# Message stages of a four-layer graph network: one-hots and column numbers in a bank of PSUM

### Which function is being tuned?

```python
h = jax.nn.silu(edge_scalars @ W1 * c)          # radial network of an edge
w = h @ W2 * c2                                 # 192 (layer 0: 224) weights of an edge
es, ev = h_s[edge_src], h_v[edge_src]           # gather of 64 + 3*32 numbers of a node
e0, e1 = edge_attr[:, :1], edge_attr[:, 1:4]
m_s1 = w1 * es * e0
m_s2 = w4 * jnp.einsum('eci,ei->ec', ev, e1)
m_v1 = (w2 * es)[:, :, None] * e1[:, None, :]
m_v2 = w3[:, :, None] * ev * e0[:, :, None]
...
agg = jax.ops.segment_sum(mid, edge_dst, num_segments=n)
...
x = _layernorm(x + layer(x), axis=-1)
```

### What was edited?

A bank of PSUM (`marks`, 512 float32 a partition) is added. Its first 32 columns hold the column numbers, copied there once a stage; the next 256 hold the two one-hot buffers that lay in SBUF. The comparison reads the numbers from PSUM and writes the one-hot to PSUM; the product with the harmonics, the sum for the count and the rare repeat for a group that spans more nodes read it there. With 1 bank for `hid`, 4 for `wps` and 2 for `win`, PSUM is then full. Nothing else changes.

```diff
-        oh = h.sb(name + "oh", [P, 2, TPG, NB])
+        marks = h.ps(name + "marks", [P, 512])
+        iota, oh = marks[:, 0:NB], marks[:, NB:NB + 2 * TPG * NB].rearrange("p (e t n) -> p e t n", e=2, t=TPG)
...
-        win_zero = h.sem(name + "win_zero")
+        win_zero, iota_ready = h.sem(name + "win_zero"), h.sem(name + "iota_ready")
...
                 v.memset(win[:, :, 0:W], 0.0).then_inc(win_zero, 1)
+                v.tensor_copy(iota, k.iota[:, :]).then_inc(iota_ready, 1)
+                v.wait_ge(iota_ready, 1)
...
-                        v.tensor_tensor(oh[:, e, :, :], over(k.iota[:, :], 1, TPG),
+                        v.tensor_tensor(oh[:, e, :, :], over(iota, 1, TPG),
                                         over(k.key[:, bass.ds(g * TPG, TPG)], 2, NB), ALU.is_equal).then_inc(oh_ready, 1)
...
                         v.tensor_tensor(ohy[:, e, :, :, :], over(oh[:, e, :, :], 2, 4), harmonics(g), ALU.mult)
...
-                                link(v.tensor_tensor(oh[:, o, :, :], over(k.iota[:, :], 1, TPG),
+                                link(v.tensor_tensor(oh[:, o, :, :], over(iota, 1, TPG),
                                                      over(key[:, :], 2, NB), ALU.is_equal))
```

### Where does the old version spend its time?

How to read it: one execution, slowest core, us unless ns; L and a number is a source line. 1 busy time by engine, 2 the same in 40 slices (tenths; PEclk the granted TensorE clock), 3 DMA queues, 4 the chain that set the end, 5 groups by cost and what they waited for, 6 DMA issues and landing times. The chain is left out here.

```text
span 6608.8 us, 160960 instructions
## 1 busy us (share of the span) xinstructions
PE 4893.1 (74%) x45499; PEld 3805.1 (58%) x45500; DVE 4868.5 (74%) x11098; ACT 2091.6 (32%) x6090; POOL 4327.2 (65%) x4249
## 2 busy tenths in 40 slices
PE   5666667488888888888888577766666677767765
PEld 3444445377777777777777566644444454444544
DVE  5777776488888988889888754577777756666665
ACT  1000001266666666666666400300000020000001
POOL 5777775077777777777777155277777727777771
PEclk8888888799999999999999799888888886787677
DMA  3333332133333333333333166122222212222221
GB/s 107 87 90 88 89 88 72 39 89 95 91 91 91 91 91 91 91 91 91 91 91 91 38 189 185 54 70 70 70 70 70 70 40 68 67 67 67 67 67 35
DMA packets 401393, 545.13 MB, mean 82 GB/s; under 512 B 144934, under 2 KB 283318, under 8 KB 401180
## 3 DMA queue, kind: packets, MB, share of 16 engines
q0 software_dynamic: 193920, 331.22, 20.3%
q1 hardware_dynamic: 207388, 212.84, 11.1%
HBM read 464.79 MB, written 78.90 MB: 82 GB/s over the span
## 5 line engine op out<-in xcount | busy, mean ns | idle before, releaser
L796 POOL DMA_INDIRECT e_rows<-tab,e_idx x2424 | 2385.7, 984 | 810.7 <-issue 677.1
L1063 POOL DMA_INDIRECT acc<-tabx,a_idx x1616 | 1693.1, 1048 | 864.9 <-issue 466.9
L841 PE MATMUL e_wps<-e_w,e_hidT 64*128 64x192 f32 (+1 forms) x4848 | 805.6, 467 | 922.4 <-DVE e_hidT L910 921.7
L841 PEld LDWEIGHTS e_wps<-e_w,e_hidT 64*128 64x128 f32 x4848 | 551.5, 256 | 1133.4 <-DVE e_hidT L910 1015.2
L826 PE MATMUL e_win<-e_feat,e_ohy 128*32 128x96 f32 (+1 forms) x19392 | 1061.4, 339 | 27.7 <-DVE e_feat L904 27.4
L826 PEld LDWEIGHTS e_win<-e_feat,e_ohy 128*32 128x32 f32 x19392 | 726.0, 134 | 466.1 <-issue 319.4
L895 DVE TENSOR_TENSOR e_feat<-e_wps,e_rows 128x256 f32<-128x256 f32 x606 | 257.2, 424 | 923.9 <-DMA e_rows<-tab,e_idx 893.6
L904 DVE TENSOR_TENSOR e_feat<-e_wps,e_rows 128x384 f32<-128x384 f32 (+1 forms) x1616 | 719.8, 496 | 0.0
L1126 PE MATMUL a_c<-acc,a_buffer 128*128 128x64 f32 (+1 forms) x4848 | 624.8, 272 | 122.0 <-ACT a_buffer L1104 122.0
L1126 PEld LDWEIGHTS a_c<-acc,a_buffer 128*128 128x128 f32 (+1 forms) x4848 | 590.4, 192 | 144.1 <-issue 144.1
L815 ACT ACTIVATE e_idx<-src 128x4 int32 (+1 forms) x606 | 123.5, 205 | 1686.3 <-DMA e_rows<-tab,e_idx 1666.7
(11 more groups left out here) (250 smaller groups left out, 7811.8 us busy)
## 6 DMA issues: line engine op xcount, KB each, us to landing
h_d<-a_buffer SPq DMA_DIRECT2D x202, 322.0 KB, 2.6
s_hin<-h_d SPq DMA_DIRECT2D x202, 322.0 KB
e_rows<-tab,e_idx POOLq DMA_INDIRECT x2424
e_ein<-in_e64T SPq DMA_DIRECT2D x202, 128.0 KB
acc<-tabx,a_idx POOLq DMA_INDIRECT x1616
a_ein<-in_e_h SPq DMA_DIRECT2D x202, 64.0 KB
e_ein<-in_e16T SPq DMA_DIRECT2D x202, 32.0 KB
tab<-p_rows SPq DMA_DIRECT2D x36, 160.0 KB
```

What stands on the lines that cost most here:

```text
L796: pool.indirect_dma_start(out=rows[:, s, t, :], out_offset=None, in_=k.tab0, in_offset=bass.IndirectOffsetOnAxis(ap=idx[:, s, t:t + 1], ax ...
L841: mm = pe.matmul(wps[:, e, 2 * u + j, 0:WC], hidT[half, edges], w2[half, :], start=True, stop=True)
L1063: pool.indirect_dma_start(out=rows[:, b, q, :], out_offset=None, in_=table, in_offset=bass.IndirectOffsetOnAxis(ap=idx[:, b, end, q:q + 1] ...
```

### How fast was the old version?

| | |
|---|---|
| median of 3 runs | 6607.68 us (6606.84 to 6612.67) |
| span of the profiled execution | 6608.8 us |
| VectorE busy | 4868.5 us (74%), 11098 instructions |
| GpSimd busy | 4327.2 us (65%), 4249 instructions |
| TensorE busy (matmul) | 4893.1 us (74%) |
| ScalarE busy | 2091.6 us (32%) |
| `messages`, start of first to start of last gather | 68.6 to 1112.5, 4282.1 to 5320.5, 5446.8 to 6484.8 us |

### What was predicted before the run?

The prediction took GpSimd's chain of gathers to bound the message stages. From 6608 us it took 90 us of gather time, giving 6518, rounded up to 6520 for waits; 8 times in 10 between 6505 and 6570.

### Did it help?

Run time went down by 1.3%.

The changed kernel takes 6521.93 us (median of 4 runs, 6520.66 to 6526.19) against 6608.86 us before (4 runs): ratio 0.9867, 95% interval 0.9853 to 0.9881, that is 87 us or 1.3% faster.

The account below looks back on a forecast made before the run.

Parts of the forecast that it names:

- GpSimd's chain of gathers bounds the stages, VectorE has idle time: Message stages: gathers run 0.3 us apart; VectorE waits 923.9 us in all, 1.5 us a group, so its durations are off the path.
- Two SBUF sources are what holds a gather: Message loop: GpSimd's index read is held up while VectorE reads two SBUF operands; the change leaves no such instruction.
- The reading: That two SBUF operands hold a gather: 1.16 us for one started inside the product, 0.95 for one inside L904.
- The size: 984 less the median 947, times 2424, 90 us: Gathers of the three message stages lose their 37 ns above the median, 90 us, all on the path.
- A few us of waits would come back: Waits appearing as GpSimd gets quicker: the sum of 6518 us was rounded up to 6520.
- PSUM operands cost VectorE little: Message loop: a PSUM source costs little; a PSUM destination, even at 0.2 us a group, fits the 1.5 us of idle.
- The way to a slower kernel: Product and comparison four times slower, about 2.0 us together: VectorE becomes the limit, about 6900 us; chance of slower 0.05.

### Why was the prediction right?

The main cause of the 87 us: in the kernel before, a gather that GpSimd began while VectorE was running the product with the harmonics or the comparison (the two instructions of the loop with both sources in SBUF) was held, and gathers back to back set the pace of the message stages. With one source of each in PSUM the gathers fell from 984 to 945 ns in the mean, 94.6 us over 2424, and the stages lost 94.7 us. Four variants were measured beside 19 further runs of the kernel before, which took 6599.73 us.

- *GpSimd's chain of gathers bounds the stages, VectorE has idle time.* Right, though of GpSimd's idle time 677.1 of 810.7 us was the issue between two gathers and the rest waits for other engines. With an extra VectorE instruction of 0.68 us in each group, one source in PSUM, the changed kernel took 6523.46 us against 6599.73 before, the same gain as with the one-hot alone moved (6524.13 us). VectorE's work was not on the path.
- *Two SBUF sources are what holds a gather.* Right. With the same extra instruction reading both sources from SBUF the kernel took 6597.96 us: all of the gain lost by the place of one source. With the one-hot alone in PSUM the kernel took 6524.13 us; with the column numbers alone, 6597.18. So the product is nearly the whole effect (83.1 of 91.7 us before), and the column numbers' move is worth little. With the one-hot alone in PSUM the comparison, whose sources both stay in SBUF and whose destination is in PSUM, still held 43 gathers; with the column numbers alone in PSUM, where it writes to SBUF, it held none. The destination does not count. The reading rested on two rows of one timeline; that it held for all of them was found afterwards.
- *The size: 984 less the median 947, times 2424, 90 us.* Measured 94.6 us on the gathers. Taking the mean down to the median is close when nearly all unheld gathers are alike. They are: their mean was 946.4 ns before, and is 945.1 after. This 1.3 ns makes about 3 of the 94.6 us; it has no cause shown here. The other 91.7 us are what the held gathers took beyond 946 ns.
- *A few us of waits would come back.* The prediction allowed 2 us; 7 us came back, outside the message loops (5 us between the last gather of layer 0 and the first of layer 2, 2 us between those of layers 2 and 3). This is not read as an effect of the change: the first stretch took 3169.7 us before and 3174.7 after, but 3170.8 with the one-hot alone in PSUM, which has the whole gain, and 3173.8 with the column numbers alone, which has none. The two small misses cancel, which is luck: 6520 predicted, 6522 measured.
- *PSUM operands cost VectorE little.* Right: the product stayed at 681 ns, the comparison rose from 278 to 293 ns. The way to a slower kernel that the prediction named, both instructions streaming four times slower, did not come. Its sum was also off: four times 0.68 and 0.28 us would add 2.9 us a group, not 2.0 (2.0 is the product's share), and by the prediction's own working the time would be near 7400 us, not 6900.

The Trainium skill, "SBUF — State Buffer" (section "Who interferes with whom"), says that a VectorE instruction with two SBUF inputs contends with a GpSimd instruction that reads SBUF. These traces agree: 640 gathers that began inside such an instruction were held before, none after, when the loop has no such instruction, and 505 again with the extra instruction that has two sources in SBUF. The Trainium skill, "SBUF — State Buffer" (section "SBUF: two separate sides"), says that whichever of the two starts first gets the shared pair of ports for the whole instruction. The traces agree where VectorE starts first (a held gather ends 820 ns after the VectorE instruction does), and not where GpSimd does: with the one-hot alone in PSUM, comparisons that began up to 20 ns after a gather took 321 ns in the mean against a median of 290, not the gather's 945 more. The Trainium skill, "SBUF — State Buffer" (section "Who interferes with whom"), infers that a VectorE instruction with two SBUF inputs does not hold up the making of a GpSimd DMA's descriptors. The runs cannot tell the parts of an indirect gather apart, but its GpSimd instruction as a whole is held.

What stays open is which part of the gather is held; that it is the read of the row indices in SBUF, as the prediction has it, was argued only.

### What carries over to other kernels?

Where GpSimd's indirect DMAs set the pace, look at the spread of their durations, not at their mean or at idle time: a median of 947 ns with a maximum of 1467 was the sign of the gain, while the profile's page showed GpSimd simply busy. Sort the long ones by what VectorE ran at their start, and give the instructions found so at most one SBUF source (here a small operand, read again and again, that fitted into a free bank of PSUM), the long ones first; a source from PSUM cost VectorE at most 2 ns an instruction here. The mean of the gathers less their median, times their number, was the gain to within 5%.

That sum is a gain only where gathers set the pace. The attention layer, which the change leaves alone, has the longer tail: 1616 gathers, median 949 ns and longest 2136, 164 us beyond 946 ns in all before and still 157 after. From the page and the VectorE groups of the kernel before (L1231 is the first VectorE instruction there to read the gathered rows):

```profile
L1063 POOL DMA_INDIRECT acc<-tabx,a_idx x1616 | 1693.1, 1048 | 864.9 <-issue 466.9
...
L1231 DVE TENSOR_TENSOR acc<-acc 128x640 f32<-128x640 f32 x202 | 165.5, 819 | 18.7 <-DMA acc<-tabx,a_idx 14.8
```

VectorE waited 14.8 us in all for these rows, against 893.6 us in the message stages. So little of the 164 us looks to be on the path there; no run tried to remove it.

### What did the runs show of the hardware?

- **The hold is exact.** In the kernel before, over the 628 gathers that began inside the product or the comparison with at least 160 ns of it left, the time added was what was left of that instruction less 126 ns, to within 13 ns (113 to 132). A held gather thus ends 820 ns after the VectorE instruction does; one that starts with less than 126 ns left is not held at all (25 cases, longest 949 ns). So what is held of a gather comes some 126 ns after its recorded start. The attention layer, with other instructions and tiles, gives the same number: inside VectorE instructions with both sources in SBUF, 573 of 574 such gathers took what was left less 126 ns more, again to within 13 ns, up to 1.19 us of it inside one of 1350 ns; the 196 that began inside one with a source in PSUM (L1260) took at most 962 ns.
- **It goes both ways, but unequally.** With both sources of the extra instruction in SBUF, 11 gathers that began within 33 ns after its start were not held (943 to 947 ns) although nearly all of the 683 ns was left, and the next, 46 ns after it, took 1456. With the one-hot alone in PSUM the border lay between 21 and 23 ns after the comparison's start; in the kernel before, a gather 33 ns after the product's start was held (1467 ns). So the border is not one fixed number. In these near ties VectorE waited instead: the extra instruction reached 755 ns (median 682), and with the one-hot alone in PSUM comparisons reached 351 ns (median 290); there, the 11 comparisons that began up to 20 ns after a gather took 321 ns in the mean. A gather thus keeps VectorE waiting for tens of ns, a VectorE instruction of 680 ns keeps a gather waiting up to 0.5 us.
- **The sum for the count got quicker from PSUM.** The reduction of the one-hot over tiles (128 elements to 32, strided) took 360 ns in the median with the one-hot in SBUF and 281 ns in PSUM; it was off the path. Most of the comparison's 14 ns (medians, 278 to 292) come from its destination: 290 ns with both sources in SBUF and PSUM written, 280 ns with a PSUM source and SBUF written, 278 ns with SBUF alone.
